# Positions of tiles 4 to 7 added on GpSimd and segments on VectorE, with the early schedule rewritten

## The edit

For tiles 4 to 7 the products with the identity are gone. GpSimd adds the positions of a pair of tiles to its gathered token rows in SBUF (the new words J2 and J3), VectorE adds the segment part from PSUM and writes h (T2 and T3, one instruction for each pair), and ScalarE's copies are gone. The word list is rewritten up to the line that begins with S44: the first transpose now follows seven d words and not eight, the second product with the centring matrix (K1) comes ahead of six of them, the second placement (p1) ahead of the first such product (K0), and the steps of scores and outputs and the measures of tiles 4 to 7 have other places.

```diff
 START = """
-e0 i p0 e1 K0 T0 p1 d d t0 t1 P02 z0 d d d N0 d N1 T1 t2 d d K1 t3 A0 P22 N2 N3 q0 r0 B0 r1 S02 p2 q1 A2 n0 u0 n1
-d w0 v0 p3 v1 B2 u1 w1 k0 q2 D0 z1 k1 r2 D1 r3 E0 q3 E1 T2 s T3 C0 u2 S22 u3 t4
+e0 i p0 T0 p1 e1 K0 d K1 t0 t1 z0 d d d P02 d N0 d d T1 t2 d N1 t3 P22 A0 q0 N2 N3 r0 q1 B0 r1 p2 S02 A2 n0 n1 u0
+v0 p3 w0 B2 d u1 v1 w1 D0 k0 z1 r2 D1 q2 k1 E0 r3 q3 E1 J2 J3 T2 s C0 T3 u2 u3 S22
 """
 
 
 
 
 PLAN = """
-n2 n3 v2 t5 w2 w3 v3 k2 s h z2 k3 C2 s t6 z3 s E2 E3 D2 h t7 P44 h s s
-D3 s N4 h
-h s s h
+n2 w2 n3 v2 v3 w3 t4 s t5 k2 k3 z2 z3 C2 s h t6 s E2 t7 E3 h D2 P44
+s D3 s h h s h N4 s
+h h s
 N5 h
-s A4
-h s s q4 B4 r4 r5 q5 s s
-A6 h h C4 N6 s
-r6 q6 B6 q7 r7 N7 s
-h h s C6 s s h h h
+s A4 s s B4
+r4 q4 q5 s N6 r5 s h
+h A6 C4 s
+r6 s q6 r7 B6 q7
+h s N7 C6 s h s h h h
...
+            def add_positions(i):
+
+                pool.wait_ge(pos_loaded[2], 16)
+                for t in (2 * i, 2 * i + 1):
+                    pool.wait_ge(tok_gathered[t], 16)
+                pair = tok_rows[:, 2 * i:2 * i + 2]
+                nc.gpsimd.tensor_tensor(pair, pair, pos_sb[:, 2 * i:2 * i + 2], ALU.add).then_inc(pos_added, 1)
+
             def low_queries(t):
...
+                elif kind == "J":
+                    add_positions(at[0])
...
-            def embedded_pair(i):
-
-                act.wait_ge(late_mm, i - 1)
-                nc.scalar.activation(h_all[:, 2 * i:2 * i + 2].rearrange("p t c -> p (t c)"), pair_psum(i), ACT.Copy
-                                     ).then_inc(late_embedded, 1)
...
+            def embed_late(i):
+
+                dve.wait_ge(placed_mm, i + 1)
+                dve.wait_ge(pos_added, i - 1)
+                tt(h_all[:, 2 * i:2 * i + 2], pair_psum(i).rearrange("p (t c) -> p t c", t=2),
+                   tok_rows[:, 2 * i:2 * i + 2], ALU.add).then_inc(late_embedded, 1)
...
                 else:
                     if kind == "T" and at[0] >= TH // 2:
+                        embed_late(at[0])
                         continue
...
                 pe.wait_ge(hot_copied if i < TH // 2 else late_hot_copied, 1)
                 for t in range(2):
                     last = mm(pair_psum(i)[:, t * C:(t + 1) * C], hotT[:, i // 2], seg_rows[:, (2 * i + t) % TH],
-                              start=(t == 0 or i < TH // 2), stop=i < TH // 2)
-                if i < TH // 2:
-
-                    last.then_inc(placed_mm, 1)
-                    return
-                pe.wait_ge(pos_loaded[2], 16)
-                mm(pair_psum(i), ident[:], pos_sb[:, 2 * i:2 * i + 2].rearrange("p t c -> p (t c)"),
-                   start=False, stop=False)
-
-            def tokens(i):
-
-                for t in (2 * i, 2 * i + 1):
-                    pe.wait_ge(tok_gathered[t], 16)
-                mm(pair_psum(i), ident[:], tok_rows[:, 2 * i:2 * i + 2].rearrange("p t c -> p (t c)"),
-                   start=False, stop=True).then_inc(late_mm, 1)
+                              start=True, stop=True)
+                last.then_inc(placed_mm, 1)
 
             def centre(k):
 
@@ -1296,8 +1293,6 @@
```

More of the change, by code:

```diff
@@ L338, in layer @@
             sem(n) for n in ("hot_ready", "hot_mm", "hot_copied", "late_hot_copied", "cen_mm", "doubled"))
-        placed_mm, placed, late_mm, late_embedded, rows_cleared = (
-            sem(n) for n in ("placed_mm", "placed", "late_mm", "late_embedded", "rows_cleared"))
+        placed_mm, placed, pos_added, late_embedded, rows_cleared = (
+            sem(n) for n in ("placed_mm", "placed", "pos_added", "late_embedded", "rows_cleared"))
         warm_ready, pool_step, dve_step, ident_ready = (
@@ L668, in _ @@
                     centred_weights(at[0])
-                elif kind == "T" and at[0] >= TH // 2:
-                    embedded_pair(at[0])
                 elif kind == "q":
@@ L1298, in _ @@
                     positions_and_segments(at[0])
-                elif kind == "T" and at[0] >= TH // 2:
-                    tokens(at[0])
                 elif kind == "K":
```

## What the kernel has to compute

```python
h = segm_table[segment_label] + pos[None, :, :] + token_table[input_tensor]
h = h + attention(layernorm(h))   # 12 heads of 16; q and k normalised per head; softmax over 1024 keys
h = h + ffn(layernorm(h))         # quantised activations and weights, 192 -> 768 -> gelu -> 192
```

## Baseline

| what | before |
|---|---|
| device time, median of 3 runs | 178.06 us (174.64 to 181.69) |
| device time of the profiled execution | 174.01 us |
| its span in the profile, slowest core | 172.2 us |
| TensorE busy | 148.9 us (86%) |
| ScalarE busy | 123.9 us (72%) |
| VectorE busy | 102.4 us (59%) |
| GpSimd busy | 39.2 us (23%) |
| exponentials of attention, ScalarE | 96 of 1026 ns each, 92.3 us |

### Profiler output for the unedited kernel

How to read it: one execution, slowest core, us unless ns; L and a number is a source line. 1 busy time by engine, 2 the same in 40 slices (tenths; PEclk the granted TensorE clock), 3 DMA queues, 4 the chain that set the end, 5 groups by cost and what they waited for, 6 DMA issues and landing times.

```text
span 172.2 us, 3898 instructions; the slowest of 8 cores (170.6 to 172.2 us)
## 1 busy us (share of the span) xinstructions
PE 148.9 (86%) x1556; PEld 79.1 (46%) x1556; DVE 102.4 (59%) x338; ACT 123.9 (72%) x161; POOL 39.2 (23%) x61
## 2 busy tenths in 40 slices
PE   0199898898899999999999999999998899988441
PEld 0099574463344544334445564434532253558320
DVE  4118979972153897872424447822485996536892
ACT  2210237699885799999998699898989999940290
POOL 4874002026800000458693000040002000000200
PEclk9999999999999999999999999999999999999975
DMA  3888859200000000000000000000000000000022
GB/s 43 166 154 119 117 110 184 66 0 4 0 0 4 2 0 4 2 4 2 4 0 0 4 0 4 0 4 0 0 4 0 0 6 0 0 4 0 0 91 91
DMA packets 3721, 5.13 MB, mean 30 GB/s; under 512 B 1100, under 2 KB 2968, under 8 KB 3704
## 3 DMA queue, kind: packets, MB, share of 16 engines
q1 hardware_dynamic: 3152, 4.09, 10.7%
q0 software_dynamic: 384, 0.79, 4.3%
q10 hardware_dynamic: 168, 0.01, 0.1%
HBM read 4.10 MB, written 0.79 MB: 28 GB/s over the span
## 4 chain that ended last, share of the span: by engine, by line
PE 63%; DVE 13%; ACT 12%; issue 3%; DMA 3%; POOL 3%; ACTq 1%; DVEq 0%
PE ps_o L1139 23%; PE ps_s L1108 13%; ACT probs L647 5%; ACT gelu L657 4%; DMA gelu<-in_L_tok_segm_table 3%; PE ps_j L1183 3%; PE ps_s L1077 3%; PE ps_j L1252 3%; PE ps_j L1210 2%; PE ps_j L1185 2%; PE ps_j L1287 2%; PE ps_s L1046 2%; PE ps_j L1222 1%; DVE kT L855 1%; DVE vq L815 1%
## 5 line engine op out<-in xcount | busy, mean ns | idle before, releaser
L647 ACT ACTIVATE probs<-ps_s 128x1024 f32<-128x1024 f32 x96 | 92.3, 1026 | 9.2 <-PE ps_s L1108 8.5
L1139 PE MATMUL ps_o<-probs,v_sb 128*32 128x256 f32 x768 | 53.4, 386 | 1.0 <-DVE qk_n L834 0.8
L1108 PE MATMUL ps_s<-qT,kT 64*128 64x256 f16 (+1 forms) x320 | 34.4, 295 | 1.5 <-ACT probs L647 1.1
L1139 PEld LDWEIGHTS ps_o<-probs,v_sb 128*32 128x32 f32 x768 | 19.0, 109 | 20.5 <-issue 10.5
L1108 PEld LDWEIGHTS ps_s<-qT,kT 64*128 64x128 f16 x320 | 11.3, 94 | 26.2 <-ACT probs L647 12.5
L574 POOL TENSOR_TENSOR h_all<-h_all,b_row 128x384 f32<-128x384 f32 (+1 forms) x3 | 4.1, 1353 | 66.4 <-DVE xq L944 66.4
L554 POOL TENSOR_TENSOR stack<-qk_n,stack 128x384 f16<-128x384 f32 x6 | 5.5, 925 | 44.5 <-DVE stack L843 25.9
L953 DVE TENSOR_SCALAR gelu<-gelu,ia,qlo 128x256 f32<-128x256 f32 (+1 forms) x18 | 7.6, 452 | 1.8 <-ACT gelu L657 1.8
L521 POOL DMA_INDIRECT o_nat<-in_L_tok_token_table,idx x8 | 7.8, 972 | 3.2 <-issue 1.9
L1210 PE MATMUL ps_j<-ident_h,stack 128*128 128x128 f16 x96 | 7.6, 220 | 0.7 <-DVE stack L849 0.3
L657 ACT ACTIVATE gelu<-ps_j,b_sb,s_sb 128x256 f32<-128x256 f32 (+1 forms) x14 | 8.0, 675 | 0.1
(11 more groups left out here) (189 smaller groups left out, 217.6 us busy)
## 6 DMA issues: line engine op xcount, KB each, us to landing
w_nat<-in_L_ffn_w SPq DMA_DIRECT2D x2, 576.0 KB, 12.3
h_all<-in_positions SPq DMA_DIRECT2D x2, 192.0 KB, 5.1
hn<-in_positions SPq DMA_DIRECT2D x1, 384.0 KB, 4.7
gelu<-in_L_ffn_alpha_a SPq DMA_DIRECT2D x1, 384.0 KB, 6.9
out<-h_all SPq DMA_DIRECT2D x1, 384.0 KB, 2.4
out<-h_all SPq DMA_DIRECT2D x2, 192.0 KB, 1.9
wqk_nat<-in_L_attn_qkv_weight SPq DMA_DIRECT2D x1, 288.0 KB, 5.9
wp<-in_proj_weight_t SPq DMA_DIRECT2D x1, 144.0 KB, 12.7
```

The lines of the kernel that those rows point to most:

```text
L647: nc.scalar.activation(probs[:, u % PROBS, 2 * pair:2 * pair + 2], ps_s[:, 2 * pair:2 * pair + 2], ACT.Exp, scale=SCORE_SCALE).then_inc(ex ...
L1108: last = mm(to, kT[rows, head // 2, m * P:(m + 1) * P], qT[rows, head // 2, first:first + width], start=True, stop=True)
L1139: last = mm(ps_o[32 * j:32 * (j + 1), columns], v_sb[:, m, (GH * group + j) * VE:(GH * group + j) * VE + 2 * D], src, start=(n == 0 and ha ...
```

## Forecast, written ahead of the run

No single engine sets the pace: TensorE's order until 18.5 us, mainly VectorE from 22 to 35. Gains of 0.7 and 0.5 us against 0.4 lost: about 0.8 us under 174.01, so 173.2 us, range 171.3 to 175.6.

## Measured

Change in run time: +1.9%.

The changed kernel took 177.74 us (median of 4 runs, 177.22 to 178.33). The ratio to the kernel before is 1.0193 with a 95% interval of 1.0132 to 1.0254: slower by about 2%. The median of before in this comparison, 176.35 us, contains two disturbed runs (181.69 and 178.06 us), which the ratio leaves out; its others were 174.64 and 174.15 us, and in the later comparisons its median was 173.31 to 173.76 us. The prediction was 173.2 us, at most 175.6.

The account below looks back on a forecast made before the run.

Parts of the forecast that it names:

- 0.4 us lost net on VectorE: Around the second query and key roots: 1.1 us of additions less about 0.7 us of moved statistics, 0.4 us lost.
- two additions of 0.56 us: On VectorE ahead of the second query and key roots, where it is nearly full: 1.1 us added.
- moved statistics: Statistics of tiles 4 and 5 go behind the scaling of tiles 2 and 3, taking about 0.7 us off VectorE.
- GpSimd, nearly idle, should have its sums done in time: GpSimd's position sums for tiles 4 to 7 would be ready when needed; no time was charged for them.
- 0.5 us from a freer TensorE and ScalarE: Between 30 and 45 us, removed identity products and ScalarE copies would give back some 0.5 us.
- 2.9 us of products taken away: Four pairs of identity products of about 0.8 us leave TensorE, mostly beside VectorE's chain, so little comes back directly.
- About 0.7 us earlier at the start: First transpose: about 0.6 us earlier from fewer d words, and ScalarE's weights copy already done; about 0.7 us in all.
- one d word fewer: Ahead of the first transpose: eight d words take 4.84 us, so dropping one starts it about 0.6 us earlier.
- ScalarE's copy of the centred weights: At the first transpose: the second weights' copy, formerly right before that transpose's result, would already be done.
- Nothing there holds the transpose: At the start: VectorE's 2.43 us wait shrinks, statistics of tiles 0 to 3 finish sooner and do not delay the transpose.
- The rival that the prediction named: VectorE's 1.1 us and GpSimd's sums delay tiles 4 to 7's norms, new score order starves exponentials: 175.5 us; no separate chance.

Follow-up runs that it names:

- run 32: Not a follow-up run: "run" is a verb here; both kernels execute 32 centring products, eight d words, ahead of the first transpose on every core.

## Afterwards

### Why the prediction was wrong

The main cause: the change made VectorE's chain behind the first transposes of queries and keys longer, and TensorE, which waits for that chain, was late and then ran at half clock. At full clock the second query and key roots started 5.48 us after tile 0's first transpose of queries, against 3.33 us before. With the chain cut to 4.26 us, and products in TensorE's gaps to hold the clock, the kernel took 174.76 us, a ratio of 1.0059 to the kernel before in place of 1.0193. The typical core (the median of the eight cores, then of the executions that the ratios use) shows both parts: its span was 170.95 us before and 173.15 us in the changed kernel, 172.03 us with the clock held by six pairs of products, and 171.10 us with the clock held on most cores and the chain cut as well.

- **"0.4 us lost net on VectorE", the step that failed first.** The forecast counted two additions of 0.56 us and took off 0.7 us for moved statistics. The additions were sized right (1.01 us for both). Left out were 1.2 us around the splits of tiles 0 and 1 (5.48 less the 4.26 us that remained with the splits restored). Two splits beside GpSimd's additions took 2.12 us and the third 0.55 us, against 1.79 us for all three before, and 0.33 us more went into a wait for ScalarE's squares between them. Moving the GpSimd additions away alone gave 177.49 us, because in the new order that wait then grew to 1.12 us ahead of the third split. Both had to go. The chain was thus 2.15 us longer, and the second exponential of attention, which also profits from the moved statistics, came 9.56 us after tile 0's first transpose, against 7.77 us before: 1.8 us, not 0.4.
- **"GpSimd, nearly idle, should have its sums done in time", true and not enough.** The sums were done in time, but they ran beside VectorE's splits, which read two operands from SBUF. The Trainium skill, "SBUF — State Buffer", section "Who interferes with whom", says that a VectorE instruction with two SBUF inputs contends with a GpSimd instruction that reads SBUF. The trace agrees: one of the two splits beside GpSimd took 1.35 us, and the third, after GpSimd had ended, 0.55 us.
- **"0.5 us from a freer TensorE and ScalarE", the sign was wrong.** With 2.9 us of products taken away TensorE had nothing to do while VectorE was late: it stood idle ahead of the transposes for 1.00, 1.08 and 0.56 us on the slowest core (core 2). It was busy 1.03 us of the 3 us from 25 to 28 us; from 28 to 31 us its granted clock was 0.51, that is 1.2 of 2.4 GHz. It fell on all eight cores. The Trainium skill, "TensorE: Matmul & The Clock Gate", section "What's actually happening", calls the half rate the default, which activity releases. The trace agrees in that the clock fell behind idle time and came back while TensorE was busy, on core 2 by 43 us. On core 5 of the profiled run of the changed kernel the clock was back at 1.00 by 34 us and the span was 171.8 us; on core 2 it was still at 0.71 from 40 to 43 us and the span was 175.1 us. With six pairs of products in the gaps the clock never fell from 25 to 50 us: 176.3 us in place of 177.74, a ratio of 1.0156 in place of 1.0193, and 1.1 us less on the typical core. The intervals of the two ratios overlap, so about 1 us for the clock's own part is an estimate. That the removed products were worth something where they stood shows under the old order: with the new embedding alone the ratio was 1.0357, and with products of the same shape kept as unused work 1.0207. They are not the only reason for the fall, since in that second run VectorE's delay still emptied TensorE and the clock fell on seven of eight cores.
- **"About 0.7 us earlier at the start", near in size by luck, and wrong for the metric.** The first transpose of all came 0.5 us earlier on the mean of the eight profiled cores (16.9 against 17.5 us). But the reason given, one d word fewer, is a miscount: both kernels run 32 of these products, eight d words, ahead of it on every core. And ScalarE's copy of the centred weights held nothing up: on the slowest cores the copy of its result began 0.56 us after the transpose did, against 0.59 us before. What came instead is that the same products, in another order, took 9.0 us from the first placement to the last product ahead of the transpose, in place of 9.7 us; why is not shown. "Nothing there holds the transpose" missed the token rows: on core 2 VectorE waited 1.27 us for them, and the transpose waited 0.97 us for VectorE. In the changed kernel's own profile no core started later than 17.6 us, but in the profiles of the five other kernels with the new early order one or two cores had the first transpose at 18.3 to 20.1 us, and the slowest core is the time. On six of these seven cores the second set of centring products took 1.86 us, in place of 1.03 to 1.20 us on the rest. With the early order put back, on top of the six pairs, the ratio went from 1.0156 to 1.0084. The intervals of these two overlap a little (from 1.0104 to 1.0118), and in two of the three other profiles with the old early order one core was late too (19.4 and 19.9 us), so this part, about 0.7%, is the least sure of the three.
- **The rival that the prediction named** was half right: VectorE's additional time did delay the kernel. But it was priced at 175.5 us, without the splits and without the clock.

The parts were measured in separate comparisons and need not add up. No run cut VectorE's chain without products in the gaps, so whether the short chain alone would hold the clock is open; with three pairs one of eight profiled cores still lost it. What the chips granted core by core is not explained: why one core's clock was down for some 3 us and another's for some 14 stays open.

### What to carry to other kernels

Time taken from an engine that waits for another engine is not a gain; it becomes idle time, and on TensorE idle time can cost the clock, here behind waits of about 1 us, so see first what ends the waits behind the removed work. Work moved to GpSimd is priced with what VectorE does beside it, and a reordered list with the waits of in-order engines at the moved words. Where the metric is the slowest of eight cores, a change has to be read on all cores: an earlier mean start was worth nothing while one core started late.

### What was not expected of the hardware

- Waits of 1.00 and 1.08 us, with 0.49 us of work between them, were followed by half the clock on a TensorE that had run at full rate for over 10 us.
- A VectorE split of 128x384 took 0.55 us alone and up to 1.35 us beside a GpSimd addition, which itself took 1.31 us there and 1.00 us when it ran earlier.
- The same eight centring products, ahead of the first transpose, took 1.03 us on one core and 1.86 us on another of the same execution, with the granted clock at 1.00 on both.
